# Four gated layers on one core: token tile 0 ahead of tile 1 from the fp4 inner layer to the last norm

## The edit

The steps of tile 0 now stand ahead of those of tile 1 from the quantization on. Tile 0 is taken to its scaling before tile 1's hidden values are formed, and to its down product before tile 1's quantization begins; `gate2` of both tiles and `add_down2` of tile 0 stand before the last three passes of tile 1. In the attention and the norm after it, steps of the two tiles alternate with tile 0 one to three steps ahead; `weight3` of tile 0, which waits for the exp of tile 0, stands ahead of `p3` of tile 1. The products of zeros in this stretch stand at other steps, 17 where there were 27. No operation, size or semaphore is otherwise different.

```diff
--- before.py
+++ after.py
@@ -180,13 +180,14 @@
 
     o += [("abs_x", 0), ("turn_w", 2), ("k3", 0), ("v3", 0), ("bq", 0), ("add_proj", 1), ("quant_x", (0, 6, 7)), ("stats", ("f2", 1)), ("quant_x", (0, 7, 8)), ("quant_x", (1, 0, 1)), ("quant_x", (0, 8, 9))]
     o += [("quant_x", (1, 1, 2)), ("norm", ("f2", 0)), ("quant_x", (1, 2, 3)), ("quant_x", (1, 3, 4)), ("quant_x", (1, 4, 5)), ("turn", ("f2", 0)), ("quant_x", (1, 5, 6))]
-    o += [("norm", ("f2", 1)), ("abs_x", 1)] + [("quant_x", (1, i, i + 1)) for i in range(6, QX_OPS)] + [("gateup2", 0), ("turn", ("f2", 1)), ("quant_h", (0, 0, 1))]
-    o += [("gateup2", 1), ("quant_h", (1, 0, 1)), ("m3", 0), ("bias3", 0)]
-    o += [("quant_h", (j, i, i + 1)) for i in range(1, QH_OPS - 2) for j in range(TT)] + [("quant_h", (j, QH_OPS - 2, QH_OPS)) for j in range(TT)]
-    o += both("abs_h") + both("gate2") + both("turn_h") + both("down2") + [s for j in range(TT) for s in (("add_down2", j), ("stats", ("a3", j)), ("center", ("a3", j)), ("norm", ("a3", j)))]
-
-    o += turn("a3") + both("s3") + both("p3") + both("turn_p3") + both("weight3") + both("out3") + added("add_out3", "f3")
-    o += normed("f3") + [("logits3", 0), ("gate_up3", 0), ("route", "3"), ("shared3", 0), ("gates3", 0), ("gate_up3", 1)]
+    o += [("norm", ("f2", 1)), ("abs_x", 1)] + [("quant_x", (1, i, i + 1)) for i in range(6, QX_OPS)] + [("gateup2", 0), ("turn", ("f2", 1)), ("quant_h", (0, 0, QH_SCALED))]
+    o += [("gateup2", 1), ("abs_h", 0), ("m3", 0), ("bias3", 0), ("quant_h", (0, QH_SCALED, QH_OPS)), ("turn_h", 0), ("down2", 0)]
+    o += [("quant_h", (1, 0, QH_SCALED)), ("abs_h", 1), ("gate2", 0), ("gate2", 1), ("add_down2", 0), ("quant_h", (1, QH_SCALED, QH_OPS)), ("turn_h", 1)]
+    o += [("stats", ("a3", 0)), ("center", ("a3", 0)), ("norm", ("a3", 0)), ("turn", ("a3", 0)), ("down2", 1), ("s3", 0)]
+    o += [("add_down2", 1), ("stats", ("a3", 1)), ("center", ("a3", 1)), ("norm", ("a3", 1)), ("turn", ("a3", 1)), ("p3", 0), ("s3", 1)]
+    o += [("turn_p3", 0), ("weight3", 0), ("p3", 1), ("out3", 0), ("turn_p3", 1), ("add_out3", 0), ("stats", ("f3", 0)), ("center", ("f3", 0)), ("norm", ("f3", 0))]
+    o += [("weight3", 1), ("out3", 1), ("add_out3", 1), ("stats", ("f3", 1)), ("center", ("f3", 1)), ("turn", ("f3", 0)), ("norm", ("f3", 1)), ("turn", ("f3", 1))]
+    o += [("logits3", 0), ("gate_up3", 0), ("route", "3"), ("shared3", 0), ("gates3", 0), ("gate_up3", 1)]
     o += [("ff3", 0), ("gated3", 0), ("shared3", 1), ("ff3", 1), ("gated3", 1), ("turn_f3", (0, 0)), ("turn_f3", (0, 1)), ("turn_f3", (1, 0))]
     o += [("down3", 0), ("turn_f3", (1, 1)), ("turn_f3", (1, 2)), ("down3", 1)] + both("add_down3")
     return o
@@ -330,8 +331,8 @@
         FILL_NO[_tile] = _filled[_tile[0]]
 
 
-FILLERS = {("turn", ("f2", 0)): [(3, None, 0)], ("turn", ("f2", 1)): [(3, None, 0)], ("turn_h", 0): [(7, "u2_used", TT), (7, "fp4_scaled", TT + 1)], ("turn", ("a3", 0)): [(4, None, 0)],
-            ("turn_p3", 0): [(4, None, 0)], ("turn", ("f3", 0)): [(5, None, 0)], ("logits3", 0): [(2, None, 0)], ("turn_f3", (0, 0)): [(2, None, 0)],
+FILLERS = {("turn", ("f2", 0)): [(3, None, 0)], ("turn", ("f2", 1)): [(3, None, 0)], ("turn_h", 0): [(5, "u2_used", TT)], ("turn_h", 1): [(6, "fp4_scaled", 2 * TT)],
+            ("turn", ("a3", 1)): [(2, None, 0)], ("turn", ("f3", 0)): [(2, None, 0)], ("turn", ("f3", 1)): [(2, None, 0)], ("logits3", 0): [(2, None, 0)], ("turn_f3", (0, 0)): [(2, None, 0)],
             ("turn_f3", (0, 1)): [(3, None, 0)], ("turn_f3", (1, 0)): [(2, None, 0)]}
```

## The computation

```python
def fp4_quant_dequant(x):                 # blocks of 16
    scale = max(max(abs(xb)) / 6, 1e-12)
    return _GRID[searchsorted(_MID, abs(xb / scale))] * sign(xb) * scale

def fp4_linear(x, w):  return fp4_quant_dequant(x) @ fp4_quant_dequant(w).T

def _L2_ffn_ref(x, w_gate, w_up, w_down): # 128 -> 352 -> 128
    h = silu(fp4_linear(x, w_gate)) * fp4_linear(x, w_up)
    return fp4_linear(h, w_down)

def _L3_xattn_ref(texto, imagen, ...):    # one head, 256 x 256 scores
    attn = softmax((texto @ Wq + bq) @ (imagen @ Wk + bk).T / sqrt(128))
    return attn @ (imagen @ Wv + bv)

...
x = x + tanh(g_ffn[2])   * _L2_ffn_ref(_layernorm(x), ...)
x = x + tanh(g_xattn[3]) * _L3_xattn_ref(_layernorm(x), ctx_1024, ...)
x = x + tanh(g_ffn[3])   * _L3_ffn_ref(_layernorm(x), ...)   # top 2 of 8 experts
```

## The kernel as it stood

| | before |
|---|---|
| time, median of 3 | 132.27 us |
| the profiled execution, its own time | 132.43 us |
| its span, slowest core (7) | 130.7 us |
| spans of the 8 cores | 129.7 to 130.7 us |
| PE, DVE, ACT, POOL busy | 77%, 80%, 57%, 9% |
| chain that ended last: PE, DVE, ACT, issue | 43%, 36%, 7%, 7% |

### Its profile

One profiled execution on the slowest core, in us unless ns is written; L12 is line 12 of the kernel. 1 busy time (PEld: TensorE's weight loads), 2 busy tenths in 40 slices (PEclk: granted clock), 3 DMA queues, 4 the chain that ended last, 5 costly groups with the idle time before them and its releaser, 6 DMA issues.

```text
span 130.7 us, 2775 instructions; the slowest of 8 cores (129.7 to 130.7 us)
## 1 busy us (share of the span) xinstructions
PE 100.4 (77%) x984; PEld 76.5 (59%) x984; DVE 104.3 (80%) x338; ACT 75.1 (57%) x175; POOL 12.4 (9%) x38
## 2 busy tenths in 40 slices
PE   0063830679899999999997878879976758889992
PEld 0032520447689999999575767769834325355472
DVE  3576798888996899995769799999986996667871
ACT  3258673315599966490699899963563312425540
POOL 6242003004000000001100000000040002204000
PEclk9999995555999999999999999999999999999999
DMA  3699999999300000000000000000000000000001
GB/s 94 140 243 277 285 326 349 315 329 304 145 0 0 0 5 0 0 0 3 0 5 5 0 0 5 0 5 0 5 0 3 0 0 3 0 0 0 5 0 40
DMA packets 3281, 9.44 MB, mean 72 GB/s; under 512 B 500, under 2 KB 1268, under 8 KB 3268
## 3 DMA queue, kind: packets, MB, share of 16 engines
q1 hardware_dynamic: 3268, 9.26, 23.6%
HBM read 9.13 MB, written 0.13 MB: 71 GB/s over the span
## 4 chain that ended last, share of the span: by engine, by line
PE 43%; DVE 36%; ACT 7%; issue 7%; DMA 3%; POOL 1%; SPq 0%; DVEq 0%; ACTq 0%
PE bank L1357 8%; PE bank L1207 6%; PE bank L1209 5%; PE bank L1208 5%; PE bank L1221 4%; DVE experts L1095 3%; DVE experts L1099 3%; DMA ctx_turned<-ctx_turned_dram 3%; PE bank L1367 3%; PE bank L1346 3%; PE bank L1394 2%; PE bank L1378 2%; DVE stats L771 1%; DVE experts L1105 1%; DVE qT_lo L763 1%
## 5 line engine op out<-in xcount | busy, mean ns | idle before, releaser
L662 ACT ACTIVATE hidden<-bank,vectors 128x256 f32<-128x256 f32 x32 | 12.5, 498 | 4.1 <-PE bank L1209 4.0
L1221 PE MATMUL bank<-identity,normed 128*128 128x128 f32 x14 | 4.3, 349 | 12.2 <-DVE normed L904 11.0
L1357 PE MATMUL bank<-experts,hidden 128*128 128x128 f32 x96 | 12.4, 278 | 0.0
L1357 PEld LDWEIGHTS bank<-experts,hidden 128*128 128x128 f32 x96 | 11.7, 192 | 0.1
L1231 PE MATMUL bank<-zeros 128*128 128x512 f16 x42 | 10.8, 379 | 0.8 <-DVE fp_hidden L1138 0.6
L1221 PEld LDWEIGHTS bank<-identity,normed 128*128 128x128 f32 x14 | 2.1, 152 | 14.9 <-issue 6.5
L1099 DVE TENSOR_TENSOR experts<-experts 128x1024 f16<-128x1024 f32 (+1 forms) x9 | 9.8, 1099 | 0.6 <-ACT experts L690 0.6
L1207 PE MATMUL bank<-weights_hi,qT_hi 128*128 128x128 f16 (+5 forms) x20 | 5.5, 295 | 4.7 <-DVE weights_lo L914 2.3
L555 POOL TENSOR_TENSOR tail_rstd<-tail_var_eps,minus_half 128x2 f32<-128x2 f32 x6 | 4.1, 691 | 51.3 <-DVE tail_var_eps L875 51.3
L683 ACT ACTIVATE experts<-bank 128x512 f32<-128x512 f32 x16 | 8.7, 603 | 0.3 <-PE bank L1394 0.2
L690 ACT CAST experts<-experts 128x1024 f16<-128x1024 f32 (+1 forms) x9 | 8.4, 949 | 0.0
(11 more groups left out here) (284 smaller groups left out, 315.9 us busy)
## 6 DMA issues: line engine op xcount, KB each, us to landing
experts<-experts_dram SPq DMA_DIRECT2D x8, 512.0 KB, 13.8
weights_stage<-weights_dram SPq DMA_DIRECT2D x3, 512.0 KB, 9.5
weights_stage<-weights_dram SPq DMA_DIRECT2D x1, 832.0 KB, 19.4
weights_stage<-weights_dram SPq DMA_DIRECT2D x1, 640.0 KB, 19.3
fp_weight_rows<-fp_rows_dram SPq DMA_DIRECT2D x1, 576.0 KB, 18.0
weights_stage<-weights_dram SPq DMA_DIRECT2D x1, 424.0 KB, 5.8
weights_stage<-weights_dram SPq DMA_DIRECT2D x1, 196.0 KB, 19.0
bias_rows<-bias_rows_dram SPq DMA_DIRECT2D x1, 131.2 KB
```

Of the source, the lines that this page charges most:

```text
L662: z = a.activation(HF[:, k % NH, i * T:(i + 1) * T], b[:, i * T:(i + 1) * T], ACT.Gelu, bias=VEC[:, m:m + 1], scale=1.0)
L1221: i = nc.tensor.transpose(b[0:rows, n * P:(n + 1) * P], src, IDENT[:, :])
L1357: mm(col(b, j), HF[:, u, h:h + P], w2(k, m), start=m == 0, stop=False)
```

## Forecast, written ahead of the run

DVE was taken to bound the quantization, then a chain of latencies between DVE, PE and ACT; filling 0.85 us, less the costs, summed to a gain of 0.2 to 0.3 us: about 132.0 us, 131.3 to 132.9 in 8 of 10 cases.

## Measured

New time over old: 1.0117, so slower.

The changed kernel takes 133.98 us (median of 4 runs, 133.58 to 134.20), the kernel before beside it 132.30 us: a ratio of 1.0117, with a 95% interval of 1.0086 to 1.0149. It is slower by 1.7 us. The profiled execution took 134.20 us, with a span of 132.4 us. Lines of kernel.py behind the changed lists stand one further down than before (L1147 is the L1146 of before). Ratios are taken over the executions in which neither half of the chip ran slower than the other, while a median takes in every execution, so a ratio can differ from the quotient of two medians.

What follows compares the result with a forecast made beforehand.

Steps and rivals of the forecast that it cites:

- the strongest way to a slower end: PE's granted clock falls to half with ten zero products fewer; fp32 products and transposes double, about 2 us, for 134.3 us.
- an early fall of the kernel before: Clock evidence: the granted clock fell to half after slices with PE at 3 and 0 tenths, but held at 5 tenths.
- The 0.85 us that DVE stood idle ahead of tile 1's hidden values: Quantization on DVE: the scaling of tile 0 fills this 0.85 us wait.
- the three small passes on the block scales: Quantization on DVE: pairs become chains of dependent single passes, about 0.4 us more over both tiles.
- The last passes of tile 1 end 0.5 us later: End of quantization: tile 0's gate factors and addition, about 0.95 us, stand ahead; the passes end near 107.8 us.
- Tile 1 is centred at about the old time: Before the attention: tile 0's statistics and centring, about 0.9 us, fit between tile 1's down product and its scores.
- Tile 0's scores go in front: Attention: tile 0's scores go through ahead of tile 1's scores.
- Tile 1's come 0.1 to 0.4 us late: Attention: tile 0's factor waits about 0.6 us for its exp ahead of tile 1's scores, delaying them 0.1 to 0.4 us.
- About 0.5 us are won back in the second half of the attention: Tile 0's addition, statistics and centring run under tile 1's exp and transposes, winning about 0.5 us.

## Looking back

### Why the prediction was wrong

The forecast was 132.0 us and a gain of 0.2 to 0.3 us; the changed kernel took 133.98 us against 132.30. The main cause of the loss is PE's clock. With ten zero products fewer, PE was busy 5.27 us instead of 6.14 between 106 and 114 us on core 3, and on seven of the eight cores of the profiled execution the granted clock then fell from 1.00 to 0.50, on five of them from about 113.5 to 120.5 us. That cost 1.33 us: from tile 0's hidden values to the end a core took 31.05 us with its clock held and 32.38 us with it fallen. With ten zero products added in the new order's gaps, 27 in all as before, and nothing else changed, no clock fell there and the kernel took 132.81 us. With the old order and 17 zero products it took 133.17 us, with a fall on five cores. The remaining 0.3 us are the order's (31.05 against 30.73 us on cores whose clock held).

The step that failed first is the place of the clock in the argument. The prediction named a fall of the clock as the strongest way to a slower end and put it at nothing in the sum; against it stood only that the clock had held before through one slice of the profile's page, 3.27 us long, with PE busy at 5 tenths. One slice says too little: the slices on both sides of that one had PE at 7 and 8 tenths, and the change thinned a longer stretch. The prediction also took an early fall of the kernel before as following slices with PE at 3 and 0 tenths; that fall began at 19.0 us, in the slice with 3 tenths, when PE had stood idle for about 1 us, so the slice with 0 tenths was not its cause. The way to a slower end was the right one. That its 134.3 us came close is partly luck: it counted 2 us with the clock low to the end and nothing for the order, where the clock was low for about 7 us and cost 1.33 us and the order cost 0.32 us. The Trainium skill, in "TensorE: Matmul & The Clock Gate", Part 1, says that the throttled state is the default and that activity releases it. The traces agree on the release: the clock came back to 1.00 after a stretch in which PE was busy all the time (on core 3 from 116 us on). They do not show the default: both kernels begin with a granted clock of 1.00 while PE is not yet busy at all. The same part says that in one kernel the release comes at different matmuls from run to run. Here it is the fall that differs, between the cores of one execution: one core held its clock with the same program and hardly any PE busy time above the lowest (5.07 of 8 us on core 2), and seven did not (5.04 to 5.43).

Point by point, for what the order does, with the clock held:

- The 0.85 us that DVE stood idle ahead of tile 1's hidden values are filled with tile 0's scaling: right. No wait stood there any more.
- Doing the three small passes on the block scales for one tile at a time, not in pairs, costs 0.4 us: mis-sized. Before, the three small passes of both tiles together took 0.80 us by the chain of waits (102.31 to 103.11 us); after, each tile's took 0.79 us by itself (99.81 to 100.60 and 104.33 to 105.12 us). In pairs the second tile's passes were almost free, so the split costs 0.78 us.
- The last passes of tile 1 end 0.5 us later: they ended 0.70 us later, by the same term; the gate factors and tile 0's addition, which moved ahead of them and were put at 0.95 us, took 0.81 us.
- Tile 1 is centred at about the old time: wrong. Its down product was added 0.33 us later (12.32 against 11.99 us after tile 0's hidden values), and nothing of that came back before the centring. DVE, freed of tile 0's work there, stood idle 1.43 us for tile 1's down product instead.
- Tile 0's scores go in front: right, 0.53 us sooner than before. Tile 1's come 0.1 to 0.4 us late behind the wait for the exp: they came 0.53 us late.
- About 0.5 us are won back in the second half of the attention: 0.18 us were (0.53 late at the scores, 0.35 at the addition). The routing began 0.32 us late, not 0.2 to 0.3 us early.

Each of these terms was a few tenths, and nearly all their errors had one sign. With tile 0's factor, which waits for the exp, put behind tile 1's scores on DVE, on top of the 27 zero products, the kernel took 132.40 us, a ratio of 1.0005 (0.9985 to 1.0024): removing this one wait gave back 0.27 of the 0.32 us that the order cost. What stays is a new order that runs as fast as the old one. What DVE gained in the 0.85 us it gave back as time of the unpaired small passes (0.78 us).

What is open is how few zero products the new order needs. With 17, six of them moved into the gaps between 106 and 114 us, the clock held from 112 to 118 us but fell at 103.6 to 105.1 us on four cores, and the kernel took 134.50 us against 132.91. Other distributions of 17, and numbers between 17 and 27, were not tried. Nor is it shown what decides which core of an execution falls.

### What to carry to other kernels

Where a kernel keeps TensorE's clock up with products of zeros in a stretch that leaves TensorE waiting, their number and places belong to the order of the work: after a reorder, compare PE's busy time in short stretches against the kernel before, on all cores, ahead of any sum of waits, and count a thinner stretch as a cost and not as a side risk. Putting one tile ahead of another pays only where the filled wait is larger than what the pairs had hidden and the new waits together: here 0.85 us were filled, the unpaired passes took 0.78 us more, and a new wait of 0.67 us for the exp came in. And an operation that waits for another engine does not belong in front of the other tile's ready work in the same queue.

### What the hardware showed that was not expected

- The fall of the clock is not the same on all cores of one execution: for the same program seven cores fell and one held in the changed kernel, five and three with 17 zero products in the old order, and in the changed kernel its length was about 7 us on six cores and 3.5 us on one. In the other three executions of the changed kernel, by the cores' mean clocks, five, five and six cores fell, not the same ones each time.
- The clock fell without a long idle time of PE: on core 7 of the changed kernel the longest in the 14 us ahead of the fall was 1.02 us.
- A fall cost less than a third of its length, and how much depends on the TensorE work on the chain in it: about 7 us cost 1.33 us in the changed kernel, and about 3.5 us over the down products cost 0.96 us on core 3 and 0.48 us on core 1 with the old order and 17 zero products. On core 3 the fp32 transposes of tile 1 went from 0.55 to 0.90 us and its twelve down products from 1.68 to 2.62 us.
- Products of zeros, harmless at full clock, go on the chain once the clock has fallen: two of them took 0.59 us at full clock and 1.06 us at half, and 2.55 of the 4.2 us of chain between the output product's start and the next layer were theirs.
- Three dependent passes on 128x24 elements took the same time for one tile (0.79 us) as for two interleaved tiles (0.80 us).
